# Row transfers without a bound, a spare row for overflow, ten early scatters and another loading order in a mixture-of-experts kernel

**Profiler page.** One profiled execution on the slowest core, in us unless ns is written; L12 is line 12 of the kernel. 1 busy time (PEld: TensorE's weight loads), 2 busy tenths in 40 slices (PEclk: granted clock), 3 DMA queues, 4 the chain that ended last, 5 costly groups with the idle time before them and its releaser, 6 DMA issues. The chain is left out here.

```text
span 1014.6 us, 17699 instructions
## 1 busy us (share of the span) xinstructions
PE 708.1 (70%) x6542; PEld 566.9 (56%) x6587; DVE 549.2 (54%) x1652; ACT 313.5 (31%) x535; POOL 252.2 (25%) x258
## 2 busy tenths in 40 slices
PE   4858377858757786973156999999205763599995
PEld 2423265446436545842145999999204542599994
DVE  6896986799499679263501333333146675022221
ACT  1004143542444355432022444444003451111110
POOL 6003011120211111016762000000575626023222
PEclk9988779979887898597577999999756675699998
DMA  4981002340631358204947888887422204688760
GB/s 136 137 130 48 0 2 46 156 63 3 199 51 14 125 211 319 96 17 146 320 142 251 288 290 291 294 283 248 130 76 68 81 26 156 244 229 249 221 195 1
DMA packets 75561, 151.73 MB, mean 150 GB/s; under 512 B 12768, under 2 KB 36064, under 8 KB 72544
## 3 DMA queue, kind: packets, MB, share of 16 engines
q1 hardware_dynamic: 62064, 124.27, 39.7%
q0 software_dynamic: 10224, 21.12, 7.4%
q10 hardware_dynamic: 3200, 5.38, 1.6%
HBM read 91.01 MB, written 60.43 MB: 149 GB/s over the span
## 5 line engine op out<-in xcount | busy, mean ns | idle before, releaser
L1375 PE MATMUL scores<-wgu,zero 128*128 128x192 f32 x512 | 98.2, 337 | 3.7 <-DMA wd<-in_wd 3.7
L750 DVE TENSOR_REDUCE block_maxima<-scores 128x10 f32<-128x1280 f32 x64 | 92.3, 1486 | 7.7 <-PE scores L400 6.7
L1032 ACT ACTIVATE E<-scores 128x1280 f32<-128x1280 f32 x64 | 77.3, 1238 | 60.6 <-PE scores L411 32.4
L1476 DVE TENSOR_TENSOR gated_up<-gated,scores 128x192 f32<-128x192 f32 x64 | 22.7, 354 | 123.7 <-ACT gated L1517 123.7
L1375 PEld LDWEIGHTS scores<-wgu,zero 128*128 128x128 f32 x512 | 85.6, 197 | 3.9 <-DMA wd<-in_wd 3.9
L1815 PE MATMUL scores<-xgT,w 128*128 128x128 f32 x736 | 87.8, 278 | 0.0
L1815 PEld LDWEIGHTS scores<-xgT,w 128*128 128x128 f32 x736 | 86.0, 196 | 0.1
L1170 POOL TENSOR_SCALAR_AFFINE_SELECT E<-E 128x256 f32<-128x256 f32 x64 | 27.2, 449 | 205.8 <-ACT E L1032 205.7
L1508 ACT COPY zero<-misc 128x512 f32<-128x512 f32 x64 | 37.5, 586 | 98.3 <-PE misc L1368 98.3
L1392 PE MATMUL scores<-wd,gated_turned 96*128 96x256 f32 x256 | 67.0, 385 | 0.5 <-ACT gated_turned L1504 0.5
L2116 POOL DMA_INDIRECT gb<-expert_outputs,gather_slots x48 | 55.0, 1147 | 33.7 <-DVE X L1939 17.0
(11 more groups left out here) (295 smaller groups left out, 1500.4 us busy)
## 6 DMA issues: line engine op xcount, KB each, us to landing
w<-in_w SPq DMA_DIRECT2D x23, 1024.0 KB, 5.0
expert_rows<-zero SPq DMA_DIRECT2D x32, 512.0 KB, 6.2
xg<-expert_rows SPq DMA_DIRECT2D x64, 256.0 KB, 3.2
expert_outputs<-xnT SPq DMA_DIRECT2D x64, 256.0 KB, 3.0
wgu<-in_wgu SPq DMA_DIRECT2D x32, 384.0 KB, 3.6
rows_by_expert<-zero SPq DMA_DIRECT2D x21, 408.0 KB, 6.0
wd<-in_wd SPq DMA_DIRECT2D x32, 192.0 KB, 3.8
w<-in_w ACTq DMA_DIRECT2D x8, 512.0 KB, 10.3
```

The source lines that it names most:

```text
L750: nc.vector.tensor_reduce(bm[:, c, h, :], scores[:, slot, 0:WIDE].rearrange("p (a n) -> p a n", n=P), AX.X, ALU.max).then_inc(s_fd, 1)
L1032: nc.scalar.activation(to[:, h, :], scores[:, k % 2, 0:WIDE], ACT.Exp, scale=SCALE).then_inc(s_fa, 1)
L1375: ins = nc.tensor.matmul(scores[:, j % 2, t * 2 * F0:(t + 1) * 2 * F0], xgT[:, j % 2, k, t * P:(t + 1) * P], wgu[:, j // GE, j % GE, k, :] ...
```

**Old kernel.**

| what | value |
|---|---|
| median of 3 runs | 1016.53 us (1013.16 to 1017.89) |
| profiled execution | 1016.34 us, its span 1014.6 us |
| PE / PEld / DVE / ACT / POOL busy | 70% / 56% / 54% / 31% / 25% of the span |
| mean granted TensorE clock | 0.837 |

**Task.**

```python
logits = x @ gate_w.T                       # (1024, 64)
scores, idx = top_k(softmax(logits), 8)
order = argsort(idx.reshape(-1)); e_sorted, tok_sorted = flat_e[order], order // 8
pos = arange(P) - starts[e_sorted]          # place of the pair within its expert
valid = pos < C                             # C = 256
xbuf = zeros((E, C, D)).at[e_sorted, pos].set(x[tok_sorted], mode="drop")
g = einsum("ecd,efd->ecf", xbuf, w_gate); u = einsum("ecd,efd->ecf", xbuf, w_up)
y = einsum("ecf,edf->ecd", silu(g) * u, w_down)
out = zeros((N, D)).at[tok_sorted].add(y[e_sorted, min(pos, C - 1)] * (s_sorted * valid))
```

**Change tried.** Six things change. The transfers that scatter and gather rows carry no bound any more; rows over capacity, whose index was beyond the bound, now get index 16384, a spare row added to `expert_rows` (the constant `BIG` is 16384 in place of 32768). The attention block issues 10 scatters early in place of 16. Several waits of GpSimd for TensorE's progress are dropped or refer to an expert one or two earlier. TensorE waits for the slots, not for the routing weights, before the first expert. SyncE loads all four weight buffers first and then the rows of eight experts, with the store of expert e - 5 ahead of the load of expert e, in place of three weight buffers and the rows of six experts with the store of e - 2 behind the load of e + 6; the first of its eight steps is written out in this form.

```diff
--- before.py
+++ after.py
@@ -37,10 +37,10 @@
 E1, F1, K1 = 8, 512, 2
 FT = F1 // P
 TL = N * K1 // P + E1 - 1
-BIG = 32768.0
+BIG = 16384.0
 LIN_AT = (0, 512, 256)
 LG = 1280
-EARLY = 16
+EARLY = 10
 NQ = 4
 GQ = (N // P // NQ) * 6
 W = N // NQ
@@ -100,15 +100,15 @@
         base0 = cf[:, 137:201]
         ones2 = cf[:, 201:265]
         NZ = E0 * CAP * D // (P * 1024)
-        xbuf = nc.dram_tensor("expert_rows", [E0 * CAP, D], F32, kind="Internal").ap()
+        xbuf = nc.dram_tensor("expert_rows", [E0 * CAP + 1, D], F32, kind="Internal").ap()
         ybuf = nc.dram_tensor("expert_outputs", [E0 * CAP, D], F32, kind="Internal").ap()
-        xb_v = xbuf.rearrange("(e n) d -> e n d", e=E0)
+        xb_v = xbuf[0:E0 * CAP].rearrange("(e n) d -> e n d", e=E0)
         yb_v = ybuf.rearrange("(e n) d -> e n d", e=E0)
         xs = nc.dram_tensor("rows_by_expert", [E1 * N + P, RW], F32, kind="Internal").ap()
         s_zf1, s_w1 = sem("sorted_rows_zeroed"), sem("ffn1_weights")
         TZ = (E1 * N + P) // P
         NZ1 = -(-TZ // 3)
-        xb_z = xbuf.rearrange("(z p n) d -> z p (n d)", z=NZ, p=P)
+        xb_z = xbuf[0:E0 * CAP].rearrange("(z p n) d -> z p (n d)", z=NZ, p=P)
 
         def chain(eng, s):
 
@@ -198,8 +198,7 @@
         def scatter(pool, k, t, rows):
             pool.indirect_dma_start(
                 out=xbuf, out_offset=bass.IndirectOffsetOnAxis(ap=isc[:, t, k:k + 1], axis=0),
-                in_=rows, in_offset=None, bounds_check=E0 * CAP - 1,
-                oob_is_err=False).then_inc(s_gb[k], 16)
+                in_=rows, in_offset=None).then_inc(s_gb[k], 16)
 
         with ExitStack() as att:
             def sba(name, shape, dt=F32):
@@ -1197,10 +1196,6 @@
                             pool.wait_ge(s_o, 2 * UNITS - 1)
                         if g == 8:
                             pool.wait_ge(s_o, 2 * UNITS)
-                        if g == 9:
-                            pool.wait_ge(s_ot, 2 * UNITS)
-                        if g == 11:
-                            pool.wait_ge(s_tr, 10)
                         scatter(pool, g // HT, g % HT, xn0[:, g % HT, :])
 
                 @block.sync
@@ -1357,7 +1352,7 @@
                             ins = nc.tensor.matmul(scores[:, 1, t * E0:(t + 1) * E0], triu if q == t else onesb,
                                                    selb[:, q, :], start=(q == 0), stop=(q == t))
                     ins.then_inc(s_rk, 1)
-                    pe.wait_ge(s_w8, 1)
+                    pe.wait_ge(s_idx, 4)
 
                     def turn(j, i):
 
@@ -1525,11 +1520,11 @@
                 @block.gpsimd
                 def _(pool):
                     for g in range(EARLY, HT * K0):
-                        if g == EARLY + 4:
+                        if g == EARLY + 6:
                             pool.wait_ge(s_tr, 12)
-                        if g == EARLY + 8:
+                        if g == EARLY + 10:
                             pool.wait_ge(s_lg, 2)
-                        if g == EARLY + 12:
+                        if g == EARLY + 14:
                             pool.wait_ge(s_rk, 2)
                         scatter(pool, g // HT, g % HT, xn0[:, g % HT, :])
                     pool.wait_ge(s_idx, 4)
@@ -1537,12 +1532,12 @@
                         for t in range(HT):
                             if t == 0 and k > 5:
                                 pool.wait_ge(s_y0, k - 5)
-                            if t == 1 and k > 1:
-                                pool.wait_ge(s_t, k - 1)
+                            if t == 1 and k > 2:
+                                pool.wait_ge(s_t, k - 2)
                             if t == 2 and k > 4:
                                 pool.wait_ge(s_th0, k - 4)
-                            if t == 3 and k > 2:
-                                pool.wait_ge(s_gu, k - 2)
+                            if t == 3 and k > 3:
+                                pool.wait_ge(s_gu, k - 3)
                             scatter(pool, k, HT + t, xn[:, t, :])
                     for j in range(NY):
                         pool.wait_ge(s_st[j], 16 * ((E0 - K0) // NY + (j == 0)))
@@ -1551,14 +1546,13 @@
                         if g == NT:
                             pool.wait_ge(s_st[1], 16 * ((E0 - K0) // NY + 1))
                         if g % 2:
-                            pool.wait_ge(s_gu, min(E0, E0 - 2 + g // 2))
+                            pool.wait_ge(s_gu, min(E0, E0 - 4 + g // 2))
                         elif g:
-                            pool.wait_ge(s_y0, min(E0, E0 - 5 + g // 2))
+                            pool.wait_ge(s_y0, min(E0, E0 - 6 + g // 2))
                         rows = (E0 - K0 + 1 + k) * CAP
                         pool.indirect_dma_start(
                             out=gb[:, g, :], out_offset=None, in_=ybuf[0:rows],
-                            in_offset=bass.IndirectOffsetOnAxis(ap=ig[:, t, k:k + 1], axis=0),
-                            bounds_check=rows - 1, oob_is_err=True).then_inc(s_gb[g], 16)
+                            in_offset=bass.IndirectOffsetOnAxis(ap=ig[:, t, k:k + 1], axis=0)).then_inc(s_gb[g], 16)
 
                 @block.sync
                 def _(sp):
@@ -1575,10 +1569,25 @@
                         sp.wait_ge(s_yv, e + 1)
                         sp.dma_start(yb_v[e].rearrange("(p t) d -> p t d", t=2), yb[:, j % NY]).then_inc(s_st[j % NY], 16)
 
-                    for w in range(NW - 1):
+                    for w in range(NW):
                         load_weights(w, w)
-                    for e in range(NB - GE):
+                    for e in range(NB):
+                        if e >= 5:
+                            store(e - 5, e - 5)
                         load_rows(e, e)
+                    store(NB - 5, NB - 5)
+                    for e in range(NB, 2 * NB - GE):
+                        sp.wait_ge(s_t, e - NB + 1)
+                        load_rows(e - NB, e)
+                        if e == NB + 1:
+                            sp.wait_ge(s_y0, GE)
+                            load_weights(0, NW)
+                        if e == NB + 3:
+                            store(4, 4)
+                            sp.wait_ge(s_y0, 2 * GE)
+                            load_weights(1, NW + 1)
+                        if e == NB + 4:
+                            store(5, 5)
 
                     def body(i, first, last):
                         for j in range(NB):
@@ -1595,7 +1604,10 @@
                             if not (first and j < 2):
                                 store((j - 2) % NB, e - 2)
 
-                    steps(sp.Fori, E0 // NB, body)
+                    body(1, False, False)
+                    with sp.Fori(2, E0 // NB - 1) as i:
+                        body(i, False, False)
+                    body(E0 // NB - 1, False, True)
                     store(NB - 2, E0 - 2)
                     store(NB - 1, E0 - 1)
                     for j in range(NY):
@@ -2115,8 +2127,7 @@
                             pool.wait_ge(s_pr, 2 * q)
                         pool.indirect_dma_start(
                             out=gb[:, g % NG, :], out_offset=None, in_=ybuf,
-                            in_offset=bass.IndirectOffsetOnAxis(ap=ig[:, t, k:k + 1], axis=0),
-                            bounds_check=E0 * CAP - 1, oob_is_err=True).then_inc(s_gb[g % NG], 16)
+                            in_offset=bass.IndirectOffsetOnAxis(ap=ig[:, t, k:k + 1], axis=0)).then_inc(s_gb[g % NG], 16)
                     nc.gpsimd.memset(rows1[:, :, :, D:RW], 0.0).then_inc(s_tok, 1)
                     pool.wait_ge(s_gw, 32)
                     pool.wait_ge(s_tok, 1)
@@ -2131,8 +2142,7 @@
                             for t in range(GROUPS[x].start, GROUPS[x].stop):
                                 pool.indirect_dma_start(
                                     out=xs, out_offset=bass.IndirectOffsetOnAxis(ap=slots[:, k, t:t + 1], axis=0),
-                                    in_=rows1[:, k, t, :], in_offset=None, bounds_check=E1 * N - 1,
-                                    oob_is_err=True).then_inc(s_sc, 16)
+                                    in_=rows1[:, k, t, :], in_offset=None).then_inc(s_sc, 16)
 
                     def add_to_output(t):
                         pool.wait_ge(s_yc, t + 1)
```

**Predicted.** The prediction took GpSimd and the transfers it paces to bound the kernel where the change acts. Its terms 4.0 + 3.7 + 2.2 + 2 gave 12 us of 1016.5, so 1004.5 us, range 996 to 1010.

**Outcome.** Faster: a run takes 1.6% less time than it did.

The changed kernel takes 1000.14 us (median of 4 runs, 999.22 to 1001.06), against 1017.04 us for the kernel before in the same comparison: a ratio of 0.9841, 95% interval 0.9813 to 0.9869, so the gain of 1.6% is clear of the noise. The span of the profiled execution goes from 1014.6 to 997.5 us, 17.1 us less; the mean granted TensorE clock from 0.837 to 0.843.

A forecast was written before the change was run, and what follows sets the result against it.

The forecast's parts named there:

- The gap among the scatters: Second tile's scatter at 512.19 waits for the first turned rows, 4.0 us over the usual 0.30; one expert more slack removes it.
- The fourth weight buffer: Loaded at 543.57 behind expert 7's rows, TensorE waits 3.66 us for it; loaded at the front, that goes (3.7 us).
- The wait between gathers: Gathers at the block's end wait 2.2 us for the gate matmul; with the wait relaxed, that goes.
- The bound: Each bounded transfer has a 29 ns move on GpSimd's queue; some 100 on the path give about 2 us.
- a shorter instruction: If the transfer instruction also gets shorter without the bound, 0.05 us each would give 5 us more; not in the sum.
- What it counted as nothing: Second tile's scatters begin near 496.7 as before, since GpSimd must still issue all 32 of the first tile: no gain.
- The block's end: Attention block with ten early scatters in place of sixteen should end some 6.5 us sooner; not a term of the sum.
- The way to no gain: New load order makes TensorE wait around experts 6 to 10 at 1.2 GHz, giving back 12 us: 1017; slower 0.03.

The follow-up runs named there:

- run 127: Not a label of a run: the words say that TensorE has run 127 matmul instructions by the end of the 505 to 545 us window, in place of 102.

**Why the prediction was right in direction and range, and short in size.**

It forecast 1004.5 us, 12 us less than before, from four terms (three waits and the bound of the indirect transfers); measured were 1000.1 us and 17 us. The main cause is as forecast: waits on the path through GpSimd's row transfers and the first experts are gone, and the stages behind them keep the gain. In the traces 4.1 us are a gap between two scatters, 4.0 us (the stall put back alone) a wait of TensorE for weights, 2.3 us a wait between two gathers, and 1.7 us lie ahead of the second tile's scatters; together 12.1 of 17.1 us. Most of the rest lies where gathers lost their bound: 3.7 us between the 16th and the 64th gather, and 0.6 us at the first, against some 2 us forecast for all transfers. The last 0.8 us is one store that landed sooner.

- **The gap among the scatters (forecast 4.0, measured 4.1 us).** The tenth scatter of the second tile waited until the first expert's rows were turned. The size was right, the cause only half: the prediction gave it all to the looser wait and counted nothing for issuing ten scatters ahead of the barrier in place of sixteen. But either is enough. With sixteen early scatters and the old wait put back the kernel took 1004.0 us and the gap was back (4.11 us, the second tile's 32 scatters in 43.3 us); with the old wait and ten early ones it was not (39.7 us), nor with sixteen and the looser wait (39.5 us). Ending the block 8 us earlier also starts the weight transfers of ScalarE's queue earlier (from 481.8 us on, not 489.8), which filled DMA (418 GB/s between 497 and 505 us in the kernel before) while the first rows should land; the first rows were turned from 505.6 us on in place of 510.0. With sixteen early scatters in the changed kernel they were turned from 510.1 us on, so the earlier block end is what brings them forward; that it does so through the crowded DMA is read from the order of events, not tested alone. Part of the gap of before was the bound: the rows were turned at 511.09 us, where the bound's move stands, and the scatter started 1.1 us later, against 0.3 us behind turned rows in the kernel without bounds that had the gap back.
- **The fourth weight buffer (forecast 3.7, measured 4.0 us).** SyncE loaded it behind the rows of expert 7, which wait for a scatter. With the old order put back alone the kernel took 1002.4 us, TensorE waited 4.20 us for those weights, and the stretch from the last scatter to the first gather grew by 4.0 us. From expert 7 on one gate matmul follows the other every 2.82 us, before and after, so nothing is made good.
- **The wait between gathers (forecast 2.2, measured 2.3 us).** With the old waits put back and ten early scatters the first sixteen gathers took 22.0 us, as before the change, and 19.7 us without.
- **The bound (forecast about 2 us, by 29 ns moves on GpSimd's queue).** This step failed. Where one transfer follows another the move was hidden: scatters start 1.273 us apart without it and 1.277 with it. The cost lies in two other places. The first is the gather instruction itself: 1.02 us with a bound that reports an index beyond it, 1.006 with one that skips it silently, 0.954 with none, in 64 instructions (with all bounds put back the kernel took 1002.8 us, with a silent one on the gathers alone 1003.4). A scatter hardly changes (0.969 to 0.972 with the silent bound and 0.970 without; 0.982 to 0.986 with the reporting one in the second MoE part and 0.969 without). The second is a transfer that starts behind a wait. The first gather of the block after the MoE block started 1.56 us after VectorE's first instruction in three executions with bounded gathers, 1.03 to 1.04 us in five without; the MoE block's own first gather started 0.8 to 0.9 us after the store that it waits for had landed, against 0.2 to 0.3 us. The first 16 gathers hide the longer instruction (0.2 us), the other 48 show it: 2.8 us between the means of executions with and without, 3.7 in the pair of before and after. With the 0.6 us at the first gather that is 3.4 to 4.3 us. The prediction named a shorter instruction as what could bring 5 us more, but left it out of the sum; of a hundred moves of 29 ns, 2.9 us, it had taken about 2.
- **What it counted as nothing.** The second tile's scatters began 1.7 us sooner, 1.5 of them also with sixteen early scatters: the 21st scatter had waited 1.34 us (usual: 0.30) for the second turn of normed rows, and that condition was loosened by two scatters. The block's end came 8.0 us sooner, not the 6.5 it forecast; the tenth and the sixteenth scatter of before already start 7.7 us apart. No term of the sum hung on that.
- **The way to no gain** was that TensorE would wait anew around experts 6 to 10 and stay at the lower clock for three or four experts more. It did not come about. The granted clock between 505 and 545 us did fall, 0.78 to 0.73 (1 is the upper level, 2.4 GHz), but expert 6's gate matmul, at the lower level (1.2 GHz), took 2.77 us in place of 2.93 right behind the stall of before, and from expert 7 on a gate matmul takes 1.47 us in both kernels. Expert 7's starts at 544.56 us in place of 554.55. From 545 to 690 us the clock was at the upper level and TensorE busy without a pause (145.0 of 145 us, before 140.9 us at a mean clock of 0.98). Windows of before and after, 505 to 545 us: busy time of PE, PEld, DVE, ACT and POOL with their instructions, granted clock, DMA share, GB/s:

```profile
505.00:545.00 40.00, 22.15 (x102) 18.48 (x102) 4.89 (x10) 8.76 (x19) 24.64 (x26) 0.78 0.48 160
```

```profile
505.00:545.00 40.00, 28.72 (x127) 24.96 (x128) 5.92 (x12) 10.37 (x23) 23.25 (x24) 0.73 0.57 189
```

TensorE has run 127 matmul instructions by the end of it in place of 102, at the lower mean clock.

That the duration hangs on the form of the bound, with the same bytes moved, agrees with the Trainium skill, "DMA: Bandwidth & Descriptors", section "SWDGE vs HWDGE vs iDMA", by which a core of GpSimd computes the descriptors of such transfers in software. By the Trainium skill, "Perfetto Trace Analysis", section "DMA Instruction — SWDGE (GPSIMD)", the profiled end of the instruction is the end of descriptor generation and not of the data; the trace agrees, 0.95 us for an instruction whose rows land 3.0 us after issue (median).

The spare row costs nothing that can be seen: the software queue moves 21.12 MB in 10224 packets before and after. That suggests that hardly a row is over capacity with these inputs; what many such rows would cost is not shown.

Of the 5.5 us saved between last scatter and first gather, 4.0 are the loads and 0.6 the earlier start of the first gather without its bound. Another 0.8 us is the landing of the store that this gather waits for, 3.3 us after its issue in the execution of before and 2.3 to 2.8 in seven others; why it landed later there is open. Two parts of the change were not undone singly. TensorE's wait for the slots in place of the routing weights is one; before and after alike the profile ends its wait for the first turned rows with the rows' own load. The waits dropped among the early scatters are the other; those scatters already followed one another after 0.30 us before. So no gain is seen from either.

**What to carry to other kernels.**

Where one engine issues transfers back to back, its own gaps are the sum to make: a wait on a consumer is free only while the consumer is ahead, and two changes that each remove the same gap count once, so undo them singly and together. A load that comes behind a wait in a queue in order inherits that wait; put loads that depend on nothing first. Price a bound by the duration of the transfer instruction, and count that only where those instructions set the pace; add a later start for each transfer that begins behind a wait on the path, and leave out the setup move between transfers that follow one another.

**What the runs showed of the hardware that was not expected.**

- An indirect gather of 128 rows of 1 KB costs GpSimd 0.954 us without a bound, 1.006 with a silent one, 1.019 to 1.022 with one that reports errors; a scatter of 128 rows of 1 KB takes 0.970 us without and 0.969 to 0.972 with a silent one.
- The 29 ns register move of a bound was almost wholly hidden in the 0.30 us between two transfers that follow one another, but a bounded transfer started 0.5 to 0.8 us later than an unbounded one at the head of a block (1.56 us after VectorE's first instruction, 1.03 without), behind a landing that it waited for (0.8 and 0.25 us) and behind a TensorE instruction that it waited for (1.1 and 0.3 us).
- The end of the attention block takes 2.2 to 2.4 us from the last scatter's end to the first instruction of the next block, and GpSimd 2.8 to 3.1 us between two transfers; at the end of the MoE block it is 5.6 to 6.1 us from the last gather's end to VectorE's first instruction.
